# One-hots from a half tile's first node, logits from the layer's output and the stored rows

### What is the reference?

```python
def layer(x, src, dst, edge_attr, W1, b1, W2, b2, gamma, beta):
    msg = relu(x[src] + edge_attr)                          # 20000 x 512
    h = x + segment_sum(msg, dst, num_segments=1250)
    h = x + (relu(h @ W1 + b1) @ W2 + b2)
    return (h - h.mean(0)) * rsqrt(h.var(0) + 1e-5) * gamma + beta

def moe(x, router_w, w_gate, w_up, w_down):
    logits = x @ router_w.T                                 # 1250 x 8
    topk_vals, topk_idx = top_k(logits, 2)
    weights = softmax(topk_vals)                            # spread to 1250 x 8 as dense_w
    g, u = einsum('sd,edh->esh', x, w_gate), einsum('sd,edh->esh', x, w_up)
    y = einsum('esh,ehd->esd', silu(g) * u, w_down)
    return einsum('esd,se->sd', y, dense_w)

x = x + layer(layernorm(x), src, dst, ...)
x = x + moe(layernorm(x), ...)
```

### What was edited?

A step's table now has five entries: the one-hots' first column in a list of nodes, the number of windows, the first tile, the number of pieces, and the side. Where all destinations of a step lie within 128 nodes of the first node of the half tile in which they begin, one unit is made for the step, over those 128 nodes. If they cross into the next tile, its product is added twice, to two tiles, each time with a mask of rows. Other steps go on as before, tile by tile. The logits no longer come from the turned and normed rows: with the mean taken off the router's rows, they are the sum of two products in turned form, one with the layer's output `oT`, one with the stored turned input `xnT` (times its standard deviation), so that one turn of an 8-row result remains. The expert's first weight pieces are loaded and split earlier, `out` gets its first rows earlier, and the fillers (`keep_warm`) between the turns are gone.

```diff
-    PARTS = [(0, 3), (3, 6), (6, 8), (8, NT)]
+    PARTS = [(0, HALF), (HALF, NT)]
+    LT_ORDER = [(0, 0), (0, 1), (1, 0), (0, 2), (1, 1), (1, 2)]
+    LT_BANKS = (3, 4, 6, 7, 3, 4)
...
+            sp.wait_ge(s_w12l, 1)
+            load_gu(0, 0)
             sp.wait_ge(s_w12l, 2)
             load_gu(0, 1)
             sp.wait_ge(s_ul, NC * KD)
             load_gu(0, 2)
-            sp.wait_ge(s_l1, NC * KD)
-            load_gu(0, 0)
+            sp.wait_ge(s_wl, 1)
+            load_gu(0, 3)
+            sp.wait_ge(s_wl, 2)
+            load_dn(0, 0)
...
@@ VectorE: the edge steps
             def accumulate(u):
 
                 k = dve.snap(behind, min_val=0, max_val=NT - 1)
-                dve.wait_ge(s_seg, u * J)
-                dve.wait_ge(s_acc, u)
-                a = agg[:, bass.ds(k, 1), :].rearrange("p a d -> p (a d)")
+                q = dve.snap(side_behind, min_val=0, max_val=2)
+                n = dve.snap(pieces_behind, min_val=1, max_val=2)
                 b = ps[:, bass.ds((u + 1) % 2, 1), :].rearrange("p a d -> p (a d)")
-                dve.tensor_tensor(a, a, b, ALU.add).then_inc(s_acc, 1)
+                with dve.Fori(0, n) as i:
+                    until = dve.snap(added, min_val=1, max_val=2 * NSTEP * NT)
...
+                    dve.wait_ge(s_seg, u * J)
+                    dve.wait_ge(s_acc, until)
+                    dve.scalar_tensor_tensor(out=a, in0=b, scalar=own, in1=a, op0=ALU.mult, op1=ALU.add).then_inc(s_acc, 1)
+                    dve.reg_add(added, added, 1)
 
             def segment(g, width=J):
-
-                lo, hi = (dve.value_load(span_v[0:1, k, bass.ds(g, 1)], min_val=0, max_val=NT - 1) for k in (0, 1))
-                with dve.Fori(lo, hi + 1) as k:
+                offset, windows, tile, pieces_of, side = (
+                    dve.value_load(span_v[0:1, k, bass.ds(g, 1)], min_val=lowest, max_val=highest)
+                    for k, lowest, highest in ((0, 0, 2 * NP - P), (1, 1, NT), (2, 0, NT - 1), (3, 1, 2), (4, 0, 2)))
+                with dve.Fori(0, windows) as w:
...
                     accumulate(u)
-                    dve.reg_mov(behind, k)
+                    dve.reg_mov(behind, tile + w)
+                    dve.reg_mov(pieces_behind, pieces_of)
+                    dve.reg_mov(side_behind, side)
                     dve.reg_add(unit, unit, 1)
...
@@ TensorE: the edge steps
             def segment(g, r, count, width=J):
-                lo, hi = (pe.value_load(span_v[0:1, k, bass.ds(g, 1)], min_val=0, max_val=NT - 1) for k in (0, 1))
-                with pe.Fori(lo, hi + 1) as k:
+                windows = pe.value_load(span_v[0:1, 1, bass.ds(g, 1)], min_val=1, max_val=NT)
+                pieces_of = pe.value_load(span_v[0:1, 3, bass.ds(g, 1)], min_val=1, max_val=2)
+                with pe.Fori(0, windows) as w:
...
@@ TensorE: the logits
-            keep_warm(18)
+            def logits(i, ks):
+
+                part, n = LT_ORDER[i]
+                lo, w = CHUNKS[n]
+                out = ps[0:NX, LT_BANKS[i], 0:w]
...
+                for k in ks:
+                    if part:
+                        last = pe.matmul(out, rwT[:, k, :], oT[:, k, lo:lo + w], start=(k == 0), stop=(k == KD - 1),
+                                         skip_group_check=True)
+                    else:
+                        last = pe.matmul(out.rearrange("p (c n) -> p c n", n=P), rwT[:, k, :],
+                                         xnT[:, lo // P:(lo + w) // P, k, :], start=(k == 0), stop=(k == KD - 1),
+                                         skip_group_check=True)
...
+            def turn_logits(part, last_product):
+                pe.wait_ge(s_ltc, last_product + 1)
+                for c in range(NT):
+                    last = turn((2, 6)[part], c * NX, LT[0:NX, part, c * P:(c + 1) * P], NX)
+                last.then_inc(s_log, 1)
...
-            for c in range(NT):
-                if c >= 3:
-                    keep_warm(10 if c == HALF else 3)
-                turn_layer(c)
-                if NT - 4 <= c < NT - 4 + LEAD:
-                    turn_token(c - (NT - 4))
-                elif c >= NT - 4 + LEAD:
-                    token_and_logits(c - (NT - 4 + LEAD))
-            for c in range(4 - LEAD, NT):
-                token_and_logits(c)
+            pe.wait_ge(s_rwt, 1)
+            front, back, every = range(KD // 2), range(KD // 2, KD), range(KD)
+            logits(0, every)
+            logits(1, every)
+            turn_layer(0)
+            turn_layer(1)
+            turn_layer(2)
+            logits(2, front)
...
+            turn_layer(8)
+            turn_layer(9)
+            turn_logits(0, 3)
+            turn_logits(1, 5)
```

More of the change, by code:

```diff
@@ L67, in gnn_moe_program @@
     SRING = 3
-    X1_BANKS, X2_BANKS = (0, 1, 5), (3, 4, 7)
-    PARTS = [(0, 3), (3, 6), (6, 8), (8, NT)]
[L70 to L73, removed]
+    X1_BANKS = (0, 1, 5)
+    PARTS = [(0, HALF), (HALF, NT)]
+    LT_ORDER = [(0, 0), (0, 1), (1, 0), (0, 2), (1, 1), (1, 2)]
+    LT_BANKS = (3, 4, 6, 7, 3, 4)
     assert H == 2 * BANK
@@ L141, in gnn_moe_program @@
         node = sb("node", [P, NP], F16)
+        nodes = at("nodes", O_G + 96 * KB, [2 * NP], F16)
+        sides = at("sides", O_G + 101 * KB, [4])
         onehot = sb("onehot", [P, J, P])
@@ L153, in gnn_moe_program @@
         span_i = sb("span_i", [1, 2, NSTEP], I32)
-        span_f = sb("span_f", [1, 2, NSTEP])
-        span_v = sb("span_v", [1, 2, NSTEP], I32)
+        span_f = at("span_f", O_G + 93 * KB, [4, NSTEP])[0:1]
+        half_i = at("half_i", O_G + 94 * KB, [NSTEP], I32)[0:1]
+        tile_s = at("tile_s", O_G + 94 * KB + KB // 2, [2, NSTEP])[0:1]
+        plan = at("plan", O_G + 95 * KB, [5, NSTEP])[0:1]
+        span_v = at("span_v", O_G + 102 * KB, [5, NSTEP], I32)[0:1]
         vecs = sb("vecs", [4 * KD, P])
@@ L159, in gnn_moe_program @@
         rwT = sb("rwT", [P, KD, NX])
+        rw_mean = sb("rw_mean", [NX, 1])
+        LT = at("LT", O_G + 56 * KB, [2, NP])
+        std = sb("std", [P, NT])
+        Lx = sb("Lx", [P, NT, NX])
         bst = sb("bst", [P, KD, NC, 6])
@@ L319, in _ @@
             load_gu(0, 2)
-            sp.wait_ge(s_l1, NC * KD)
-            load_gu(0, 0)
+            sp.wait_ge(s_wl, 1)
+            load_gu(0, 3)
+            sp.wait_ge(s_wl, 2)
+            load_dn(0, 0)
+            sp.wait_ge(s_x1, HALF)
+            sp.dma_start(xrows(out, 0, HALF), x_sb[:, 0:HALF, :]).then_inc(s_sum0, 16)
             sp.wait_ge(s_x1, NT)
-            sp.dma_start(xrows(out, 0, NT - 1), x_sb[:, 0:NT - 1, :]).then_inc(s_sum0, 16)
+            sp.dma_start(xrows(out, HALF, NT - 1), x_sb[:, HALF:NT - 1, :]).then_inc(s_sum0, 16)
             sp.dma_start(out[(NT - 1) * P:N, :], x_sb[0:LASTN, NT - 1, :]).then_inc(s_sum0, 16)
+            sp.wait_ge(s_wl, 3)
+            load_dn(0, 1)
             def rest(e):
@@ L534, in _, with turned_logits @@
                                    scale=bsc[:, 1, m:m + 1]).then_inc(s_bna, 1)
[L535 to L541, removed]
+            def turned_logits(i):
+                part, n = LT_ORDER[i]
+                lo, w = CHUNKS[n]
+                act.wait_ge(s_lt, i + 1)
+                act.copy(LT[0:NX, part, lo:lo + w], ps[0:NX, LT_BANKS[i], 0:w]).then_inc(s_ltc, 1)
+            for i in range(4):
+                turned_logits(i)
             for q, (a, b) in enumerate(PARTS):
+                if q:
+                    for i in range(4, len(LT_ORDER)):
+                        turned_logits(i)
                 act.wait_ge(s_var2, q + 1)
@@ L546, in _ @@
                 for c in range(a, b):
[L547 to L559, removed]
+                    act.wait_ge(s_lt, 2 if c < 2 * EARLY else 4)
+                    act.activation(xn[:, c, :], x_sb[:, c, :], ACT.Identity, bias=shift[:, c:c + 1],
+                                   scale=rstd[:, c:c + 1]).then_inc(s_x2a, 1)
+                act.wait_ge(s_x2a, b)
+                act.dma_start(xrows(x2_dram, a, b), xn[:, a:b, :]).then_inc(s_x2d, 16)
             act.wait_ge(s_d, 1)
@@ L588, in _ @@
             high(3, 0)
+            act.wait_ge(s_sum0, 48)
             for i in range(NSUB):
@@ L698, in _ @@
             dve.wait_ge(s_tps, 2)
[L700 to L703, removed]
+            bounds = ps[0:1, 6, 0:2 * NSTEP].rearrange("p (t g) -> p t g", t=2)
+            fresh(dve.tensor_copy(span_f[:, 1, :], bounds[:, 1, :]))
+            link(dve.tensor_copy(span_i[:, :, :], bounds))
+            fresh(dve.tensor_scalar(half_i[:, :], span_i[:, 0, :], 6, None, ALU.arith_shift_right))
+            link(dve.tensor_scalar(span_v[:, 0:2, :], span_i[:, :, :], 7, None, ALU.arith_shift_right))
+            fresh(dve.tensor_copy(span_f[:, 0, :], half_i[:, :]))
+            link(dve.tensor_copy(tile_s[:, :, :], span_v[:, 0:2, :]))
             for g, (a, b) in enumerate(GROUPS):
@@ L707, in _ @@
                 dve.tensor_copy(agg[:, a:b, :], xn[:, a:b, :]).then_inc(s_agg0, 1)
```

(160 more changed lines are left out.)

27 lines of the change are left out of this document (13 added, 14 removed).

### What does the profiler show before the change?

The page is one execution under the profiler, slowest core; times in us unless marked ns, Lnnn a source line. Parts: engine busy times, 40 slices in busy tenths (PEclk is TensorE's granted clock), DMA queues, the critical chain, the costliest instruction groups (busy, mean ns, idle before and its releaser), DMA issues.

```text
span 772.7 us, 11798 instructions
## 1 busy us (share of the span) xinstructions
PE 693.5 (90%) x3291; PEld 530.0 (69%) x3292; DVE 468.3 (61%) x801; ACT 358.7 (46%) x406; POOL 251.3 (33%) x242
## 2 busy tenths in 40 slices
PE   0548999799999999994999999999999999999994
PEld 0413333233434788692897998989989899898993
DVE  7538799588797445848775654636546365453420
ACT  2539497477697423541353443425434254342310
POOL 1577777767740000001302404115041150411201
PEclk9859999899999899965999999999999999999997
DMA  8899999999991013082655735637356373562100
GB/s 292 305 409 400 399 402 405 401 362 406 406 385 57 1 56 110 1 284 66 232 181 191 244 119 186 196 123 243 109 183 201 131 248 109 167 209 81 43 0 35
DMA packets 72594, 161.83 MB, mean 209 GB/s; under 512 B 6361, under 2 KB 39145, under 8 KB 67576
## 3 DMA queue, kind: packets, MB, share of 16 engines
q1 hardware_dynamic: 51808, 98.52, 36.0%
q0 software_dynamic: 17888, 57.63, 20.5%
q10 hardware_dynamic: 2872, 5.37, 2.0%
HBM read 148.63 MB, written 13.51 MB: 210 GB/s over the span
## 4 chain that ended last, share of the span: by engine, by line
PE 66%; POOL 9%; DVE 8%; issue 6%; DMA 5%; DVEq 2%; ACT 2%; ACTq 0%; POOLq 0%
PE ps L1092 18%; PE ps L1096 17%; PE ps L1094 17%; POOL xg L364 9%; PE ps L1140 8%; DMA xg<-xn_rows,srcT 3%; PE ps L1086 3%; PE ps L1235 2%; DVEq L743 1%; DVE stats L656 1%; DVE onehot L748 1%; DVE gu_l L879 1%; ACT ps L472 1%; DMA x_sb<-in_x_dram 1%; DVE dn_l L879 1%
## 5 line engine op out<-in xcount | busy, mean ns | idle before, releaser
L1140 PE MATMUL ps<-ea,onehot 128*128 128x512 f32 (+1 forms) x386 | 183.2, 623 | 29.0 <-DVE onehot L748 21.5
L364 POOL DMA_INDIRECT xg<-xn_rows,srcT x157 | 150.1, 956 | 71.5 <-issue 45.4
L1092 PE MATMUL ps<-rT_h,gu_h 128*128 128x352 f32 x512 | 165.2, 323 | 0.5 <-DVE rT_l L964 0.5
L1096 PE MATMUL ps<-rT_h,gu_l 128*128 128x352 f32 x512 | 165.4, 323 | 0.0
L1094 PE MATMUL ps<-rT_l,gu_h 128*128 128x352 f32 x512 | 164.7, 322 | 0.0
L1140 PEld LDWEIGHTS ps<-ea,onehot 128*128 128x128 f32 (+1 forms) x386 | 72.9, 197 | 108.8 <-issue 97.7
L408 POOL DMA_INDIRECT out_dram<-y_sb,target x24 | 25.7, 1073 | 285.5 <-DVE y_sb L981 282.6
L724 DVE TENSOR_TENSOR ea<-ea,ps 128x1024 f32<-128x1024 f32 (+1 forms) x79 | 92.2, 1208 | 24.7 <-ACT ps L472 24.7
L472 ACT COPY ps<-xg 128x1024 f32 (+2 forms) x79 | 78.2, 1007 | 56.6 <-DMA xg<-xn_rows,srcT 31.8
L1092 PEld LDWEIGHTS ps<-rT_h,gu_h 128*128 128x128 f32 x512 | 96.1, 188 | 1.5 <-DVE rT_l L964 1.0
L1096 PEld LDWEIGHTS ps<-rT_h,gu_l 128*128 128x128 f32 x512 | 97.0, 189 | 0.0
(11 more groups left out here) (189 smaller groups left out, 846.3 us busy)
## 6 DMA issues: line engine op xcount, KB each, us to landing
ea<-in_edge_attr_dram SPq DMA_DIRECT2D x39, 1024.0 KB, 8.1
raw<-in_L_ffn_w_gate_dram SPq DMA_DIRECT2D x32, 512.0 KB, 3.7
raw<-in_L_ffn_w_up_dram SPq DMA_DIRECT2D x32, 512.0 KB, 5.4
raw<-in_L_ffn_w_down_dram SPq DMA_DIRECT2D x32, 512.0 KB, 4.2
xg<-xn_rows,srcT POOLq DMA_INDIRECT x157, 9.8
x_sb<-in_x_dram SPq DMA_DIRECT2D x3, 768.0 KB, 6.7
xn_rows<-xn ACTq DMA_DIRECT2D x3, 768.0 KB
out_dram<-x_sb SPq DMA_DIRECT2D x1, 2304.0 KB
```

The costliest lines, as they stand in the source:

```text
L364: pool.indirect_dma_start(xg[0:parts, slot, j, :], None, xn_dram[:, :], bass.IndirectOffsetOnAxis(ap=srcT[0:parts, g, j:j + 1], axis=0)).t ...
L1092: pe.matmul(o, lh, rh, start=first, stop=False, skip_group_check=True)
L1096: ins = pe.matmul(o, ll, rh, start=False, stop=last, skip_group_check=True)
L1140: pe.matmul(acc, onehot[0:parts, j, :], ea[0:parts, r, j, :], start=(j == 0), stop=(j == width - 1)).then_inc(s_seg, J // width)
```

### How long did it take before?

| what | value |
|---|---|
| time, median of 3 | 774.9 us (772.12 to 776.7) |
| the profiled execution's own time | 774.73 us |
| its span | 772.7 us |
| PE busy | 693.5 us, 90% |
| DVE busy | 468.3 us, 61% |
| ACT busy | 358.7 us, 46% |
| POOL busy | 251.3 us, 33% |
| one-hots (line 748) | 193, for products of 39.0 to 247.8 us |
| first logits read by DVE (line 890) | 347.39 us |
| first expert product (line 1092) | 370.72 us |

### Faster or slower?

Run time went up by 8.7%.

| | before | after |
|---|---|---|
| time, median | 774.95 us (772.12 to 776.7, 4 runs) | 841.73 us (840.6 to 843.48, 4 runs) |
| ratio | 1 | 1.0867 (95%: 1.0828 to 1.0907) |
| span of the profiled execution (own time) | 772.7 us (774.73) | 838.6 us (840.72) |
| last addition to the nodes ends | 248.4 us | 322.8 us |
| layer's first turn (first product after the batch norm) | 317.1 us | 393.2 us |

The change is slower by 8.7%. The edge stage is the part up to the last addition to the nodes. The milestones of the two profiled executions say where the time went: the edge stage ends 74.4 us later; from there to the first turn it is 1.8 us more (70.4 for 68.7); from the turn to the logits 10.4 us less (19.9 for 30.3); from the logits to the end 425.4 us against 425.3. Together 65.9 us of span.

What follows compares the result with a forecast made beforehand. The prediction took DVE's queue to pace the edge steps at 6.0 us, over the gathers' 5.0. Its sum was 774.9 + 28 (edge stage) - 9 (middle) = 794, shaded to 788 us, range 757 to 810.

Steps and rivals of the forecast that it cites:

- Place and mechanism: Edge steps, DVE's queue: three more loads, 0.73 us apart, add 2.2 us, of which the 2.35 us addition hides none.
- The size of a step: Edge steps: about 2.2 us uncovered turns a 3.8 us step into 6.0 us, longer than the gathers' 5.0.
- the +28: Edge stage: with some 36 steps left at 60 us, it ends near 276 us instead of 248.
- The gain from fewer products: Edge stage: nine of 48 unit products go, 33 us of PE, but only 6 to 7 us come off the end.
- the backlog: End of the edge stage: some two steps that PE works off after about 230 us, worth 6 to 7 us.
- strongest way to the other side: Edge steps stay below 5.0 us as loads overlap: 6.5 + 9 us gained, 759 us; faster by over 0.5% had 0.36.
- The middle: From the layer's first turn at 317.1 us: turning back takes some 20 us, logits at about 338 us, 9 us less.
- PE's clock: Edge stage: PE idle two fifths of the time, so its clock may fall; no size given, left out of the sum.
- The shading: Whole kernel: 794 us lowered to 788 because part of the register loads may overlap.

### Why was the prediction wrong in size, though it had the sign and the place?

The main cause of the 66.8 us is VectorE's instruction queue in the edge steps: it reads five registers a step from a table where it read two, and a step takes 6.9 us on average, over 36 steps, instead of the 5.0 that four gathers at 1.25 us allow. With the five register loads of a step packed into two, and all else of the change kept, the kernel took 770.4 us instead of 841.7, and the edge stage ended at 251.4 us instead of 322.8. That edit also made the gaps at the loop's end go (below), so the 71.4 us hold both effects.

- *Place and mechanism.* The prediction said that three more register loads, one every 0.73 us, would outgrow the 2.35 us addition that hides two of them. The loads came every 0.72 us. Three unused loads alone, put into the kernel before, made it 820.1 us instead of 772.6. This step held.
- *The size of a step, the term that failed.* It was put at 6.0 us and the stage's end at 60 + 36 x 6.0 = 276 us; the mean from 61 to 311 us was 6.94 us and the end 322.8. From the first of these 36 steps to the last it was 249.9 us, against 180.6 us before. The missing 46.8 us are these. Steps with one addition mostly took 6.2 to 6.7 us, and the last five 5.2 to 5.7, which makes about 10 us over the 36. Each of nine steps adds its product a second time, 1.25 us, 11 us together: the prediction counted nine products that go, and not that their additions stay and are now in the queue's path. Three gaps at the loop's end make 12.4 us (below). From the last step's addition to the stage's end there are another 11.4 us, where the sum set none; as before had 8.6 there, the +28 compared a sum without this tail with a 248 that holds it. The last 1.4 us are a later start.
- *The instruction fetch, missed altogether.* The changed kernel's loop over eight steps has 372 instructions on VectorE; before it had 236. With 136 instructions that a branch always skips put into the kernel before, it took 804.6 us instead of 774.1, with three gaps of 10.7 to 10.8 us where the loop jumps back. The changed kernel has three of 4.6, 4.0 and 3.7 us in the same place. In the run with the skipped instructions each gap is two stalls of 4.9 to 5.9 us, one after the jump back and one after the branch that skips; the changed kernel has only the first kind. The Trainium skill, "Runtime: NRT & Kernel Launch", section "Instruction fetch mechanics", says that most engines' instruction memory holds 512 instructions, refilled in blocks of 256, and that a taken branch to a block that isn't held must wait for its fetch. The runs agree in kind: loops of 236 to 308 instructions jump back with no such gap, loops of 348 to 375 with one, and the traffic of one instruction queue doubles from 0.11 to 0.25 MB. By the page's figure alone a body of 348 would still fit; that the blocks' borders decide is an inference, not shown.
- *The gain from fewer products.* The prediction took 6 to 7 us for the backlog that PE (TensorE) works off at the end, and its strongest way to the other side (759 us, if a step stays under the gathers' 5.0) rested on it. This was wrong. With two loads a step and no second additions, PE had nine unit products fewer than before and VectorE waited 32.0 us for the gathers by way of ScalarE, and the stage still ended at 249.5 us against 248.4 before. In both kernels the last gather is issued between 222 and 225 us, and the last five steps start within 0.6 us of one another, from 224 to 240 us, 3.7 to 4.4 us apart. The gathers have five buffers, so that these are the steps then still on their way is an inference. So the 33 us of PE time bought nothing: with the old edge steps under the changed middle the kernel took 766.8 us, with the new ones and two loads 770.4.
- *The middle.* Predicted: the logits about 20 us after the layer's first turn, 9 to 10 us earlier than before. Measured: 19.9 us in place of 30.3. This step held. By medians the change without its edge steps is worth 5.8 us (766.8 against 772.6). The sum missed 1.8 us more from the stage's end to the first turn (0.8 us with the old edge steps); what costs them was not tried.
- *PE's clock.* It was left out of the sum, and the waits bear that out: the granted clock fell from 0.98 to 0.85 of full speed over the stage, and a product that took 3.70 us at 2.4 GHz took 5.4 us in one step of the changed kernel, but PE was waiting for one-hots for 104.7 us of the stage. With the five loads packed into two it came back to 0.96.
- *The shading.* 6 us were taken off because some of the loads might overlap. None did: the five loads came one every 0.72 us.

What stays open is the split of the 74.4 us into loads, loop and fetch. Three loads alone cost 46 us on the old steps; the loop over pieces with the second additions cost 25.6 us while five loads stayed, and 1.9 us once there were two; gaps made up 12.4. They don't add; where a step stays below the gathers' 5.0 us, what is taken off it gains little.

### What carries over to other kernels?

A register load in VectorE's queue took 0.7 us here, and no busy share shows it. In a loop over steps, pack what the queue needs into one or two words, take it apart with shifts, and count the queue's time for a step beside the engines'. Count the instructions of an unrolled loop's body as well: here a body that grew from 236 to 372 paid 3.7 to 4.6 us at each jump back. And ask first what paces the stage: here the gathers did, so nine fewer products gained nothing, and what the queue took above the gathers' 5.0 us a step was paid in full.

### What did the runs show of the hardware that was not expected?

- A register load from a table in SBUF took 0.30 to 0.32 us on VectorE's queue, and 0.72 us from one to the next where the value is used, 0.61 where it is not.
- 136 instructions that are always skipped cost 30.5 us through three jumps back of a loop, 10.7 to 10.8 us each. The queue stalled twice each time, 5.7 to 5.9 us after the jump back and 4.9 to 5.2 us after the skip. A single stall at a jump back took 3.7 to 4.6 us in the changed kernel and 5.1 to 5.9 us in the one without its loop over pieces.
- A wait's releaser can mislead where the queue is late: at 107.11 us the trace puts 1.80 us of idle time ahead of the one-hots down to the product before. The same 1.80 us stand as "issue" at 188.84 us, and in the chain there the one-hots follow the queue's fifth load, not PE.
